# ScalarE writes x from the accumulator into PSUM first, and GpSimd multiplies the swapped copy

### What does this kernel compute?

```python
e = stack([tbl_m[ids[:, m]] for m in range(32)], axis=1)      # b m d: 2048 x 32 x 16
xk = e
for W in (W0, W1, W2):                                        # W: 32 x hk_1 x 64
    xk = relu(einsum('bmd,bhd,mhk->bkd', e, xk, W))
    outs.append(sum(xk, axis=2))
z = concatenate(outs + [dense_ctx], axis=1)                   # 2048 x 208
h = relu(z @ W_top1 + b_top1); h = relu(h @ W_top2 + b_top2)
y = h @ W_top3
```

### What was edited?

ScalarE writes relu(acc) straight into `x_ps`. The SBUF copy that GpSimd reads, `x_pool`, becomes `s_pool`: the swapped copy, made by eight activations of 32 partitions from the bank. `s_ps` is then one copy of `s_pool`. VectorE takes 8 tiles of a layer from `x_ps`; GpSimd takes 4 tiles in layer 1 and 3 in layer 2, from the second half of the weights. TensorE starts layers 1 and 2 behind `s_pool_ready`. The embeddings are copied by half tiles, one in each step. The order on ScalarE, the place of the sums on VectorE, the place of the gathers on GpSimd and of the transposes in layer 2 change too, and the first 128 rows of W_top1 are loaded in swapped order, in four transfers instead of one.

```diff
-POOL_TILES = {1: 3, 2: 4}
+POOL_TILES = {1: 4, 2: 3}
 GROUPS = ((0, 3), (3, 2), (5, 3))
 SLOT_TILES = 3
 NSLOT = 4
 SLOTS = {0: (("c", 0, 3), ("c", 3, 2)),
-         1: (("x", 0, 3), ("x", 3, 2), ("s", 0, 3), ("s", 3, 3), ("s", 6, 2)),
-         2: (("x", 0, 2), ("x", 2, 2), ("s", 0, 3), ("s", 3, 2), ("s", 5, 3))}
-X_SLOTS = 2
-LAST_OF_GROUP = (2, 3, 4)
+         1: (("x", 0, 3), ("x", 3, 2), ("x", 5, 3), ("s", 0, 2), ("s", 2, 2)),
+         2: (("x", 0, 3), ("x", 3, 2), ("x", 5, 3), ("s", 0, 3), ("s", 3, 2))}
+X_SLOTS = 3
+LAST_OF_GROUP = (3, 4)
 STEP_SLOTS = sum(len(v) for v in SLOTS.values())
-POOL_SLOT = {1: 3, 2: 4}
-TR_SLOT = 1
+POOL_SLOT = 4
+TR_SLOT = 2
 AHEAD = 20
+BETWEEN = 4
...
-        emb4 = sb("emb4", [P, D, P // M, M])
+        emb4 = sb("emb4", [P, D // 2, P // M, M])
...
-                for g in range(len(GROUPS)):
+                for g in range(2):
                     sp.wait_ge(slot_full, slot_of(s, 2, LAST_OF_GROUP[g]) + 1)
-                    if g == 1:
-                        sp.wait_ge(pool_full, taken(s, 2) + 1)
                     load_group(s + 2, g)
+                sp.wait_ge(pool_full, taken(s, 2) + 1)
+                load_group(s + 2, 2)
...
+                first = M // 2 * (s % 2)
                 products(s, 2)
+                if s < STEPS - 4:
+                    gather(s // 2 + 2, range(first, first + BETWEEN))
                 if s < STEPS - 1:
                     products(s + 1, 1)
                 if s < STEPS - 4:
-                    gather(s // 2 + 2, range(M // 2 * (s % 2), M // 2 * (s % 2 + 1)))
+                    gather(s // 2 + 2, range(first + BETWEEN, first + M // 2))
...
                 for k in range(len(SLOTS[1])):
                     product(s, 1, k)
-                    if k == X_SLOTS - 1 and s % 4 == 0 and s > 0:
-                        sum2(s // 4 - 1)
                 if s < STEPS - 1:
                     for k in range(len(SLOTS[0])):
                         product(s + 1, 0, k)
                 for k in range(len(SLOTS[2])):
                     product(s, 2, k)
-                    if k == X_SLOTS - 1 and s % 2 == 1:
-                        sum01(s // 2)
+                if s % 2 == 1:
+                    sum01(s // 2)
+                elif s % 4 == 0 and s > 0:
+                    sum2(s // 4 - 1)
...
-                pe.wait_ge(emb_copied, s // 2 + 1)
+                pe.wait_ge(emb_copied, s + 1)
...
-                    pe.wait_ge(x_pool_ready, taken(s, n) + 1)
+                    pe.wait_ge(s_pool_ready, taken(s, n) + 1)
...
-            def copy_emb(i):
-
+            def copy_emb(s):
+
+                i, d = s // 2, D // 2 * (s % 2)
                 act.wait_ge(gathered[i % 2], 16 * M * (i // 2 + 1))
-                if i > 0:
-                    act.wait_ge(transposed, 2 * i)
+                if s > 0:
+                    act.wait_ge(transposed, s)
                 nc.scalar.activation(emb4[:, :, :, :],
-                                     emb[i % 2][:, :, :].rearrange("p m d -> p d m").unsqueeze(2)
-                                     .broadcast_to([P, D, P // M, M]), ACT.Copy).then_inc(emb_copied, 1)
+                                     emb[i % 2][:, :, d:d + D // 2].rearrange("p m d -> p d m").unsqueeze(2)
+                                     .broadcast_to([P, D // 2, P // M, M]), ACT.Copy).then_inc(emb_copied, 1)
...
             def make_x(bank, s, layer):
 
-                n = taken(s, layer)
-                if s > 0:
-                    act.wait_ge(pool_full, n - 1)
+                if layer == 1 and s > 0:
+                    act.wait_ge(slot_full, slot_of(s - 1, 2, X_SLOTS - 1) + 1)
                 for c in range(2):
                     for half in range(2):
-                        last = nc.scalar.activation(x_pool[layer][H * half:H * half + H, c, :],
-                                                    bank[H * c:H * c + H, :], ACT.Relu)
-                last.then_inc(x_pool_ready, 1)
-                if layer == 1 and s > 0:
-                    act.wait_ge(slot_full, slot_of(s - 1, 2, X_SLOTS - 1) + 1)
-                act.wait_ge(x_pool_ready, n + 1)
-                nc.scalar.activation(x_ps[:, :, :], x_pool[layer][:, :, :], ACT.Copy).then_inc(x_ready, 1)
+                        last = nc.scalar.activation(x_ps[H * half:H * half + H, c, :], bank[H * c:H * c + H, :],
+                                                    ACT.Relu)
+                last.then_inc(x_ready, 1)
+
+            def make_s_pool(bank, s, layer):
+
+                if s > 0:
+                    act.wait_ge(pool_full, taken(s, layer) - 1)
+                for c in range(2):
+                    for quad in range(P // QUAD):
+                        of = H * c + QUAD * (1 - quad % 2)
+                        last = nc.scalar.activation(s_pool[layer][QUAD * quad:QUAD * (quad + 1), c, :],
+                                                    bank[of:of + QUAD, :], ACT.Relu)
+                last.then_inc(s_pool_ready, 1)
 
             def make_s(s, layer):
 
                 if layer == 1 and s > 0:
                     act.wait_ge(slot_full, slots_end(s - 1, 2))
-                for quad in range(P // QUAD):
-                    of = QUAD * (quad ^ 1)
-                    last = nc.scalar.activation(s_ps[QUAD * quad:QUAD * (quad + 1), :, :],
-                                                x_pool[layer][of:of + QUAD, :, :], ACT.Copy)
-                last.then_inc(s_ready, 1)
+                act.wait_ge(s_pool_ready, taken(s, layer) + 1)
+                nc.scalar.activation(s_ps[:, :, :], s_pool[layer][:, :, :], ACT.Copy).then_inc(s_ready, 1)
 
             def keep01(s, layer):
 
                 if layer == 0 and s % 2 == 0 and s > 0:
                     act.wait_ge(z01_summed, s // 2)
+                act.wait_ge(s_pool_ready, taken(s, layer + 1) + 1)
                 d = 2 * (s % 2) * DC
                 nc.scalar.activation(
                     relu01[H * layer:H * layer + H, :, d:d + 2 * DC].rearrange("k b d -> k d b"),
-                    x_pool[layer + 1][0:H, :, :].rearrange("k c (d b) -> k (c d) b", d=DC), ACT.Copy)\
+                    s_pool[layer + 1][0:H, :, :].rearrange("k c (d b) -> k (c d) b", d=DC), ACT.Copy)\
...
             copy_emb(0)
             take_x0(0)
+            copy_emb(1)
             bank = await_bank(0, 0)
             make_x(bank, 0, 1)
+            make_s_pool(bank, 0, 1)
+            make_s(0, 1)
             keep01(0, 0)
-            make_s(0, 1)
             take_x0(1)
             for s in range(STEPS):
                 bank = await_bank(s, 1)
                 make_x(bank, s, 2)
-                keep01(s, 1)
+                make_s_pool(bank, s, 2)
+                if s < STEPS - 2:
+                    copy_emb(s + 2)
                 make_s(s, 2)
-                if s % 2 == 0 and s < STEPS - 2:
-                    copy_emb(s // 2 + 1)
-                if s % 4 == 0 and s > 0:
-                    move_z2(s // 4 - 1)
-                if s < STEPS - 1:
-                    bank = await_bank(s + 1, 0)
-                    make_x(bank, s + 1, 1)
-                    keep01(s + 1, 0)
                 if s < STEPS - 2:
                     take_x0(s + 2)
                 if s < STEPS - 1:
+                    bank = await_bank(s + 1, 0)
+                    make_s_pool(bank, s + 1, 1)
+                    make_x(bank, s + 1, 1)
+                keep01(s, 1)
+                if s < STEPS - 1:
+                    keep01(s + 1, 0)
                     make_s(s + 1, 1)
                 bank = await_bank(s, 2)
                 keep2(bank, s)
+                if s % 4 == 0 and s > 0:
+                    move_z2(s // 4 - 1)
             move_z2(TILES // 2 - 1)
```

More of the change, by code:

```diff
@@ L94, in cin @@
         pool_prod = {layer: sb(f"pool_prod{layer}", [P, 2, n, CH]) for layer, n in POOL_TILES.items()}
-        x_pool = {layer: sb(f"x_pool{layer}", [P, 2, CH]) for layer in POOL_TILES}
+        s_pool = {layer: sb(f"s_pool{layer}", [P, 2, CH]) for layer in POOL_TILES}
         relu01 = sb("relu01", [P, P, D])
@@ L110, in cin @@
         h1 = rep[1][:, :, :].rearrange("p a b -> p (a b)").rearrange("p (t n) -> p t n", t=F1 // P)
-        h2 = pool_prod[2][:, :, :, :].rearrange("p c t n -> p (c t n)").rearrange("p (t n) -> p t n", t=F2 // P)
-        y_sb = x_pool[1][:, 0, :]
+        h2 = pool_prod[1][:, :, :, :].rearrange("p c t n -> p (c t n)").rearrange("p (t n) -> p t n", t=F2 // P)
+        y_sb = s_pool[1][:, 0, :]
         acc = [ps(f"acc{n}", [P, CH]) for n in range(2)]
@@ L138, in cin @@
         s_ready = sem("s_ready")
-        x_pool_ready = sem("x_pool_ready")
+        s_pool_ready = sem("s_pool_ready")
         z01_summed = sem("z01_summed")
@@ L207, in _ @@
             sp.wait_ge(pool_full, taken(s, 2) + 1)
-            sp.dma_start(wt1[0], w_top1[0:2 * H, :]).then_inc(mlp_in, 16)
+            for quad in range(P // QUAD):
+                of = QUAD * (quad ^ 1)
```

(19 more changed lines are left out.)

### What did one profiled run look like?

One profiled execution on the slowest core, in us unless ns is written; L12 is line 12 of the kernel. 1 busy time (PEld: TensorE's weight loads), 2 busy tenths in 40 slices (PEclk: granted clock), 3 DMA queues, 4 the chain that ended last, 5 costly groups with the idle time before them and its releaser, 6 DMA issues.

```text
span 1480.5 us, 13308 instructions
## 1 busy us (share of the span) xinstructions
PE 1189.2 (80%) x5136; PEld 406.4 (27%) x5136; DVE 1110.3 (75%) x409; ACT 786.7 (53%) x797; POOL 987.5 (67%) x582
## 2 busy tenths in 40 slices
PE   0269987888888888788988888788988888788898
PEld 0013222222223222222322222222322222222233
DVE  0168887878778987888778887888788887888710
ACT  0165555656535565656535565556536565555432
POOL 7677777576767877587767877587767877543300
PEclk9989999899999999999999999999999999999999
DMA  2333333033333332133333323133333323133000
GB/s 47 134 132 133 133 132 132 17 129 121 133 132 133 132 113 103 55 132 130 133 132 133 132 93 112 63 132 133 133 132 132 130 82 113 75 129 129 26 1 0
DMA packets 40151, 159.79 MB, mean 108 GB/s; under 512 B 14004, under 2 KB 22964, under 8 KB 27784
## 3 DMA queue, kind: packets, MB, share of 16 engines
q1 hardware_dynamic: 23704, 154.72, 26.7%
q0 software_dynamic: 16384, 4.23, 2.5%
HBM read 141.07 MB, written 17.83 MB: 107 GB/s over the span
## 4 chain that ended last, share of the span: by engine, by line
PE 64%; ACT 16%; DVE 10%; issue 6%; POOL 2%; DMA 2%; SPq 0%; DVEq 0%; ACTq 0%
PE acc L335 58%; DVE slot L281 9%; ACT x_pool L441 5%; ACT emb L415 4%; ACT s_ps L455 3%; PE tr L329 2%; POOL emb L225 2%; ACT relu L464 2%; DVE z_all L289 2%; ACT x_ps L447 1%; PE acc L397 1%; PE tr L397 1%; DMA rep<-rows_dram 1%; DMA rows_dram<-x0t 1%; PE tr L387 0%
## 5 line engine op out<-in xcount | busy, mean ns | idle before, releaser
L335 PE MATMUL acc<-slot,w_sb 128*64 128x512 f32 x3840 | 905.9, 623 | 160.9 <-DVE slot L281 160.9
L240 POOL TENSOR_TENSOR pool_prod<-x_pool,rep 128x3072 f32<-128x3072 f32 x64 | 501.4, 7834 | 261.9 <-ACT x_pool L441 261.9
L281 DVE TENSOR_TENSOR slot<-s_ps,rep 128x2048 f32<-128x2048 f32 (+1 forms) x192 | 565.1, 2993 | 40.4 <-ACT s_ps L455 28.3
L225 POOL DMA_INDIRECT emb<-in_tbl,ids_sb x512 | 485.4, 948 | 152.7 <-issue 150.2
L335 PEld LDWEIGHTS acc<-slot,w_sb 128*64 128x64 f32 x3840 | 280.3, 144 | 753.5 <-issue 635.6
L281 DVE TENSOR_TENSOR slot<-x_ps,rep 128x2048 f32<-128x2048 f32 (+1 forms) x128 | 321.1, 2550 | 159.3 <-ACT x_ps L447 155.9
L441 ACT ACTIVATE x_pool<-acc 64x512 f32<-64x512 f32 x256 | 151.5, 592 | 435.0 <-PE acc L335 431.9
L455 ACT ACTIVATE s_ps<-x_pool 32x1024 f32<-32x1024 f32 x256 | 260.9, 1019 | 52.4 <-DVE slot L281 49.0
L281 DVE TENSOR_TENSOR slot<-tr,rep 128x3072 f32<-128x3072 f32 x64 | 177.6, 2814 | 74.5 <-DMA rep<-rows_dram 73.2
L335 PE MATMUL acc<-pool_prod,w_sb 128*64 128x512 f32 x896 | 203.0, 592 | 0.0
L329 PE MATMUL tr<-ident,emb 128*128 128x128 f32 x256 | 48.1, 349 | 122.7 <-ACT emb L415 122.7
(11 more groups left out here) (26 smaller groups left out, 85.4 us busy)
## 6 DMA issues: line engine op xcount, KB each, us to landing
rep<-rows_dram SPq DMA_DIRECT2D x64, 1536.0 KB, 6.1
rep<-rows_dram SPq DMA_DIRECT2D x32, 1024.0 KB, 8.3
rows_dram<-x0t SPq DMA_DIRECT2D x128, 128.0 KB
emb<-in_tbl,ids_sb POOLq DMA_INDIRECT x512
w_sb<-in_W SPq DMA_DIRECT2D x2, 512.0 KB, 4.6
rows_dram<-x0t SPq DMA_DIRECT2D x32, 32.0 KB
rep<-in_W_top SPq DMA_DIRECT2D x1, 512.0 KB, 4.4
ids_sb<-in_ids SPq DMA_DIRECT2D x16, 16.0 KB, 12.2
```

The source lines that it names most:

```text
L225: nc.gpsimd.indirect_dma_start(emb[i % 2][:, m, :], None, tables[m][:, :], bass.IndirectOffsetOnAxis(ap=ids_sb[:, i % IDS, m:m + 1], axis= ...
L240: nc.gpsimd.tensor_tensor(pool_prod[layer][:, :, :, :], x_pool[layer][:, :, :].unsqueeze(2).broadcast_to([P, 2, POOL_TILES[layer], CH]), r ...
L281: nc.vector.tensor_tensor(slots[n % NSLOT][:, :, 0:width, :], x[:, :, :].unsqueeze(2).broadcast_to([P, 2, width, CH]), rep[s % 2][:, t:t + ...
L335: last = nc.tensor.matmul(bank[H * c:H * c + H, :], weight, moving[:, c, :], start=start, stop=stop)
```

### How fast was the old version?

| what | value |
|---|---|
| time, median of 3 (lowest, highest) | 1481.28 us (1480.03, 1484.12) |
| the profiled execution: time, span | 1482.28 us, 1480.5 us |
| busy share PE, DVE, ACT, POOL | 80%, 75%, 53%, 67% |
| mean granted clock of TensorE | 0.949 |
| PE starts layer 2 of five steps in a row at | 653.40, 691.27, 734.16, 778.91, 820.65 us |
| PE, four tiles at the full clock | 747.59 to 751.03 us |
| PE, the eight transposes | 1.09 us |
| DVE product of 2 tiles, of 3 tiles | 2.28 us, 3.35 us |
| ACT `x_ps` copy, `x0t` | 1.03 us, 1.02 us |
| ACT embedding copy of a tile | 3.73 us |
| DVE sum over d | 2.28 us |

### Faster or slower?

New time over old: 1.0274, so slower.

The change made the kernel slower: 1522.51 us median (1521.28 to 1524.36, 4 runs) against 1481.94 us of the kernel before in the same runs; the ratio is 1.0274, with a 95% interval of 1.0256 to 1.0293. The profiled execution has a span of 1519.5 us at a mean granted clock of 0.936 (before 1480.5 us at 0.949).

What follows compares the result with a forecast made beforehand. Bound: TensorE and its handover over ScalarE to VectorE and back. Even steps 41.2, odd 45.6, mean 43.4 us: 1.6 us more over some 31 steps, less about 8 us, giving 1522 us, range 1468 to 1542.

Steps and rivals of the forecast that it cites:

- the transposes' 5.36 us for the embedding copy: Layer 2's transposes, every second step: their 5.36 us wait for the embedding copy goes, as the half copy ends before them.
- the 3.45 us around layer 2's sum: Every fourth step: the 3.45 us around the sum behind layer 2's keep goes.
- 1.6 us a step: Mean step: 43.4 us (even 41.2, odd 45.6) against 41.8 before, 1.6 us more over some 31 steps.
- The handover: Into layer 2: first product still ends near 5.8 us; TensorE waits for the swapped copy, gap 1.76 to 3.0 us.
- The chain on ScalarE: After layer 1's matmuls: x0 to 15.5 us, swapped copy 20.3, x 22.7; VectorE starts layer 1 at 22.7 (even), 27.0 (odd).
- the lower clock behind the 3 us gap: At layer 2's start: the granted clock falls to the lower level behind the 3.0 us gap, 1.7 us more.
- Layer 1's products and last matmuls: End of each step: layer 1's products (5.54 us for five tiles) and last matmuls take 18.5 us more.
- the saving in the last steps: Last steps, which have no transposes: about 8 us less in all.
- The other side: Clock stays up after the 3.0 us gap: steps 39.5 and 43.8 us, time near 1470 us; faster by over 0.3%: 0.23.

### Why was the prediction right?

The prediction gave 1522 us with a range of 1468 to 1542; 1522.51 us were measured. The mechanism was right, but the closeness owes something to luck: the steps after the first lost 1.28 us each and not 1.6, the first one lost 7.1 us by itself, and the end gave back 5.1 us with the start in place of 8.

**The main cause.** ScalarE became the path between one layer 1 and the next, and its order tied layer 1's x to the transposes in layer 2: the swapped copy and x of layer 1 stand behind `x0t`, which has to wait for the transposes. Moving `x0t` behind them, with every operation kept, took 109 us away (1413.02 against 1522.51 us) and made the kernel 4.6% faster than the one before the change. Behind the first step, x then starts 15.0 us after the end of layer 1's matmuls and not 19.0 (even steps) or 19.6 us (odd). The second link is the relu copy, which stands behind the same x while VectorE's sum, now put ahead of its layer 1 products, waits for it: moved ahead of `x0t`, it gave 61 us, all of them in the odd steps (45.9 to 41.6 us). The third is TensorE's wait for the end of layer 2's swapped copy: with this copy cut from eight activations to four and the swap left out, the gap fell from 2.9 to 1.7 us and the kernel took 1461.38 us. That kernel also has 128 activations less, so how much of its 61 us is the wait isn't shown. No run joined two of the edits, and as the three shorten the same chain, their savings can't be expected to add up.

**The gains were real and were given back.** The prediction said that two waits would go: the transposes' 5.36 us for the embedding copy in every second step, and the 3.45 us around layer 2's sum in every fourth. Both went: after the very first transposes none waits for the copy, and the sum over layer 2 follows the product ahead of it without a wait. Even steps are shorter than before, 40.1 against 42.4 us. Odd steps are longer, 45.9 against 41.5 us, and that is more. 1.6 us a step had been forecast. Over the first 30 steps it is 1.47 us, but 7.1 of these 44.1 us are the first step, which had no term of its own. In both kernels VectorE gets the rows for layer 0 late there (its products start at 103.3 us, before at 102.6), so layer 2 and its transposes come late too, and layer 1's x, now tied to the transposes, comes 27.5 us in, not 13.4 as before. The other 29 steps lost 1.28 us each.

**The handover.** It was said that writing x to PSUM first wouldn't bring layer 2's first product earlier, as this product grew from two tiles to three, and that TensorE would wait longer, 3.0 instead of 1.76 us, for the twelve activations (four for x, eight for the swapped copy). Measured were 2.92 to 2.94 us, ended by the swapped copy, in the 29 starts of layer 2 of steps 1 to 29. The four activations into PSUM took 570 ns each, those into SBUF 592 ns before. The Trainium skill (ScalarE: Activation LUTs, section "Step-by-step: what each stage is for") says that "ScE→PSUM is faster than ScE→SBUF"; the trace agrees, by 22 ns, 0.09 us for four.

**The chain on ScalarE.** Counted from the end of layer 1's matmuls, x0 done at 15.5 us, x of layer 1 at 22.7 us, VectorE's start of layer 1 at 22.7 us in even and at 27.0 us in odd steps had been forecast. An odd step in the middle of the trace has 26.7 us (749.38 to 776.09), the even one ahead of it 21.0 us (709.76 to 730.79). The step that failed in size is the lower clock behind the 3 us gap: it was charged to each start of layer 2, 1.7 us, but came in 13 of 29 (first 20 matmuls in 6.0 to 6.2 us in place of 4.51). Ten of them were in odd steps and three in even ones, which so came to 40.1 and not 41.2 us.

**What made up for it.** Layer 1's products and last matmuls were given 18.5 us in both kinds of steps. Behind the gap of 6.3 us in odd steps TensorE resumes at a granted clock of 0.50, and it took 19.5 us in the odd step shown above (776.09 to 795.61), 19.5 to 20.0 us in all 15; even steps took 18.6 or, four of them, 19.2 us. Odd steps so came to 45.9 and not 45.6 us. And the saving in the last steps, without transposes, was put at 8 us; the 44.1 us lost over 30 steps against 39.0 us in the span leave 5.1 us for it and the start together.

**The other side.** The way to a faster kernel was said to be a clock that stays up behind the 3.0 us gap, with steps of 39.5 and 43.8 us and a time near 1470 us. The trace has such steps: behind the first one, eleven even ones with the clock up took 39.6 or 40.2 us, five odd ones 44.9 to 45.0. The mean of an even and an odd one, 42.4 us, is still above the 41.8 us of the kernel before, as the odd ones pay for the lower clock ahead of layer 1 instead. So by an estimate from these steps, a clock that stays up at this place alone wouldn't have made the kernel faster. The kernel without layer 2's swap, whose clock never fell there, took 38.4 and 43.5 us, but its gap was 1.3 us shorter too.

### What carries over to other kernels?

When an engine that works in program order makes two things, one of which waits for a distant engine, put first what the next stage waits for: here one exchanged line on ScalarE was worth 109 us of 1522, at the same work. A sum or a copy that is moved "behind" a stage has to be followed back to its producer: the sum left the middle of layer 2, but its input was made even later, and the wait went from 0 to 7.8 us. Walk the engine's order from one handover to the next with the durations of the rows; the busy shares (ScalarE 54%) say nothing of such a chain.

### What did the runs show of the hardware that had not been expected?

The granted clock behind a gap of 2 to 3 us isn't settled by the gap's length. In the kernel after, 16 of 29 starts of layer 2 behind 2.92 to 2.94 us ran their first 20 matmuls in 4.51 us at 1.00, and 13 took 5.99 to 6.21 us, at 0.52 from 756.5 to 760 us (about 1.2 of 2.4 GHz). Behind gaps of 2.80 to 2.94 us 18 of 29 were slow with x0 taken later, 21 of 29 with the relu copy earlier and 14 of 29 with x written first in layer 1; behind gaps of 1.67 us none of 30. Shorter gaps than 2.9 us brought the clock down as well: in the kernel before, 9 of 15 starts of 20 matmuls behind 2.74 us took 5.9 to 6.2 us (0.52 from 741.7 to 745 us), the other six 4.51 us, and in the kernel after 5 of 15 starts of layer 1 behind 2.2 us took 10.5 us for 40 matmuls (0.68 from 475.3 to 478.8 us), the other ten 9.9 us (1.00 from 734.3 to 737.8 us). At the starts of layer 2 of the kernel after it went with the kind of step: in even steps, whose layer 1 TensorE had begun behind a gap of some 6.3 us, 3 of 14 starts were slow, in odd ones, whose layer 1 had begun behind some 2.2 us, 10 of 15. What decides it stays open, as no run varied that alone. The Trainium skill (TensorE: Matmul & The Clock Gate, section "HAM oscillation — how this bites in real kernels") tells of a kernel that falls back to the lower clock at each wait of about 3 to 5 us between two bursts of matmuls. Here the trace agrees for the longer gaps of 6.3 us, all 15 of which were followed by 0.50; the gaps of 2.9 us are just short of those waits and were followed by it in 13 of 29 cases.
